# Consecutive-edge tiles, a histogram in thirds shared with ScalarE, and the copy of x in pieces, in a graph network kernel

### What does this kernel compute?

```python
# x [100000, 64], src and dst [50000], the edges sorted by dst; _LN is the layer norm
deg = maximum(segment_sum(1, dst), 1)                                   # in-degree of each node
x = _LN(x + segment_max(x[src] * (w[src] * w[dst])[:, None], dst))      # w = deg ** -0.5; 0 without edges
x = _LN(x + segment_sum(x[src], dst) @ W_lin.T + b_lin + x @ W_rot.T + b_rot)
def sage(x, s, d, W, b):                                                # divides by the out-degree of s
    agg = segment_sum((x / maximum(segment_sum(1, s), 1)[:, None])[s], d)
    return concatenate([x, agg], axis=1) @ W + b
y = relu(sage(x, src, dst, W1, b1))
y = relu(sage(y, dst, src, W2, b2))
y = sage(y, [src, dst], [dst, src], W3, b3)                             # both directions
x = _LN(x + y)
h = x
for l in range(3):
    m = relu(h[src] @ W_pool[l] + b_pool[l])
    h = h @ W_self[l] + segment_max(m, dst) @ W_neigh[l] + bias[l]      # 0 without edges
    if l < 2: h = relu(h)
return _LN(x + h)
```

### What does the change do?

Tile j of a group now holds the 128 consecutive edges j*128 to j*128 + 127. The host's arrays are as before; the destination indices are turned on the chip by TensorE before the first gather, and the source indices and the end-of-segment marks after the histogram. An edge's row in the edge tables moves with it, and `src_own` is computed to match. The histogram splits a node number by 384 instead of 128: two compares of 384 and one of 262 on VectorE, and for the source side a Sign activation of 262 on ScalarE, whose results are cumulative steps that are differenced once at the end. The products are six matmuls of 262 instead of four of 392. The copy of x into XH is issued a piece at a time behind each store of XA, with the loads of the weights between them, instead of all ahead of the stores. The write of XH's last columns no longer waits for the copy, and VectorE instead of ScalarE moves its tiles out of PSUM. The reciprocals of the out-degree counts are taken per edge at the start of l1.

```diff
+THIRD = 3 * P
+H3 = -(-HI // 3)
...
-        hot_lo = [[sb(f"hot_lo{k}{b}", [P, P], BF16) for b in two] for k in two]
-        hot_hi = [[sb(f"hot_hi{k}{b}", [P, HI], BF16) for b in two] for k in two]
-        count_up = sb("count_up", [P, HI], F16)
+        hot_lo = [[sb(f"hot_lo{k}{b}", [P, THIRD], BF16) for b in two] for k in two]
+        hot_hi = [[sb(f"hot_hi{k}{b}", [P, H3], BF16) for b in two] for k in two]
+        count_up = sb("count_up", [P, THIRD], F16)
...
+        flat_n = [a[:, :, :].rearrange("p j d -> p (j d)") for a in (*nrows, *nres)]
+        drow_f, srow_f, next_rows = flat_n[0][0:GROUPS, :], flat_n[1][0:GROUPS, :], flat_n[5][0:GROUPS, :]
+        steps_n = [flat_n[2 + m][:, 0:H3] for m in range(3)]
...
-        def in_order(ap):
-
-            return ap.rearrange("c (q j) -> c j q", j=ET)
+        def tile_of(ap, j):
+
+            return ap[:, j * P:(j + 1) * P]
...
+            sp.dma_start(drow[:, :], dst_rows).then_inc(drow_in, 16)
...
-            with sp.Fori(0, GROUPS) as i:
-                sp.dma_start(xh_rows[i][:, 0:D], x_rows[i]).then_inc(xh_out, 16)
...
+            def store_masks():
+                paced(sp, sp_pace, (masks_ready, 1))
+                sp.dma_start(same_d, same[:, :]).then_inc(masks_out, 16)
+                sp.dma_start(far_d, far[:, :]).then_inc(masks_out, 16)
...
+            for a in GROUP_LIST:
                 paced(sp, sp_pace, xa_in.after("xa", a))
                 sp.dma_start(edge_rows("XA")[a.n], rrows[a.q][:, :, :].rearrange("p j d -> p (j d)")).then_inc(
                     xa_out.sems[a.q], 16)
...
-            run_skewed(sp, ((0, store_x),))
...
+                sp.dma_start(xh_rows[a.n][:, 0:D], x_rows[a.n]).then_inc(xh_out, 16)
+                if a.n == 1:
+                    load_stacks()
...
+                if a.n == 13:
+                    store_masks()
...
+            paced(sp, sp_pace, (srow_ready, 1))
+            sp.dma_start(src_d, drow[:, :]).then_inc(src_stored, 16)
...
-                        sp.dma_start(src_row[q][:, :], src_tiles[at].to_broadcast([P, EG])).then_inc(
+                        sp.dma_start(src_row[q][:, :], src_d[span(at, 1), :].to_broadcast([P, EG])).then_inc(
...
-            pool.wait_ge(dst_in, 16)
+            pool.wait_ge(dst_idx, 1)
...
-                                            bass.IndirectOffsetOnAxis(edge_i[1][:, c:c + 1], 0)).then_inc(
+                                            bass.IndirectOffsetOnAxis(edge_i[2][:, c:c + 1], 0)).then_inc(
...
+            pe.wait_ge(drow_ready, 1)
+            for j in range(ET):
+                last = T.transpose(bank[7][:, j * GROUPS:(j + 1) * GROUPS], tile_of(drow_f, j), eye[0:GROUPS, 0:GROUPS])
+            last.then_inc(dst_turned, 1)
...
+            for k in range(6):
...
                     pe.wait_ge(hot_ready, 2 * i + b + 1)
+                    pe.wait_ge(step_ready, 2 * i + b + 1)
                     for k in two:
-                        for h in two:
-                            last = T.matmul(bank[2 * k + h][:, 0:HALF], hot_lo[k][b][:, :],
-                                            hot_hi[k][b][:, h * HALF:(h + 1) * HALF], start=False, stop=False,
-                                            skip_group_check=True)
+                        for m in range(3):
+                            last = T.matmul(bank[3 * k + m][:, 0:H3], hot_lo[k][b][:, m * P:(m + 1) * P],
...
+            pe.wait_ge(srow_ready, 1)
+            for j in range(ET):
+                last = T.transpose(bank[2][:, j * GROUPS:(j + 1) * GROUPS], tile_of(srow_f, j), eye[0:GROUPS, 0:GROUPS])
+            last.then_inc(src_turned, 1)
...
-                            last = T.transpose(in_order(bank[b][0:width, :])[:, j, :], stack[q][:, j, 0:width], eye[:, :])
+                            last = T.transpose(tile_of(bank[b][0:width, :], j), stack[q][:, j, 0:width], eye[:, :])
...
-                        a = key[b][:, :].rearrange("c (q j) -> c q j", j=ET)
                         for j in range(ET):
-                            last = T.matmul(bank[3 + b][:, j * D:(j + 1) * D], a[:, :, j], stacked[p.w][:, :],
+                            last = T.matmul(bank[3 + b][:, j * D:(j + 1) * D], tile_of(key[b], j), stacked[p.w][:, :],
                                             start=True, stop=True)
...
-                        last = T.matmul(bank[3 + b][:, j * P:(j + 1) * P], in_order(hid_t[b][:, :])[:, j, :],
+                        last = T.matmul(bank[3 + b][:, j * P:(j + 1) * P], tile_of(hid_t[b], j),
...
-                        last = T.matmul(bank[2][:, j * D:(j + 1) * D], in_order(back[b][:, :])[:, j, :], w, start=True,
+                        last = T.matmul(bank[2][:, j * D:(j + 1) * D], tile_of(back[b], j), w, start=True,
...
+            act.wait_ge(dve_chain, 2)
+            with act.Fori(0, GROUPS) as i:
+                for j in range(ET):
+                    c = i * ET + j
+                    act.wait_ge(hot_used, c + 1)
+                    A.activation(hot_hi[0][j % 2][:, :], count_up[:, 0:H3], ACT.Sign,
+                                 bias=hi_f[0][:, span(c, 1)]).then_inc(step_ready, 1)
...
-            for k in two:
-                for h in two:
-                    last = A.copy(deg[k][:, h * HALF:(h + 1) * HALF], bank[2 * k + h][:, 0:HALF])
+            for m in range(3):
+                n = len(range(m, HI, 3))
+                last = A.copy(deg[1][:, m::3], bank[3 + m][:, 0:n])
             last.then_inc(act_chain, 1)
+            for m in range(3):
+                last = A.activation(steps_n[m], bank[m][:, 0:H3], ACT.Copy, scale=0.5)
+            last.then_inc(steps_copied, 1)
...
-            act.wait_ge(xh_out, 16 * GROUPS)
...
-                act.wait_ge(pe_chain, 3 + k)
-                A.copy(info_t[:, k, :, :].rearrange("h l f -> h f l"),
-                       bank[k % 2][0:HT, :].rearrange("h (f l) -> h f l", f=INFO)).then_inc(info_ready, 1)
...
+                link(V.tensor_scalar(shifted[:, :], shifted[:, :], 683.0, None, ALU.mult))
+                link(V.tensor_scalar(shifted[:, :], shifted[:, :], 11, None, ALU.arith_shift_right))
                 link(V.tensor_copy(hi_f[k][:, :], shifted[:, :]))
+                link(V.scalar_tensor_tensor(out=lo_f[k][:, :], in0=hi_f[k][:, :], scalar=-float(THIRD),
+                                            in1=edge_i[k][:, :], op0=ALU.mult, op1=ALU.add))
+            link(V.tensor_scalar(hi_f[0][:, :], hi_f[0][:, :], -1.0, 0.5, ALU.mult, ALU.add))
+            dve.wait_ge(dst_turned, 1)
+            V.tensor_copy(edge_i[2][:, :].rearrange("p (g j) -> p j g", j=ET),
+                          bank[7][:, 0:COLS].rearrange("p (j g) -> p j g", j=ET)).then_inc(dst_idx, 1)
...
-                        V.tensor_scalar(hot_lo[k][j % 2][:, :], count_up[:, 0:P], lo_f[k][:, span(c, 1)], None,
+                        V.tensor_scalar(hot_lo[k][j % 2][:, :], count_up[:, :], lo_f[k][:, span(c, 1)], None,
                                         ALU.is_equal)
-                        last = V.tensor_scalar(hot_hi[k][j % 2][:, :], count_up[:, :], hi_f[k][:, span(c, 1)],
-                                               None, ALU.is_equal)
-                    last.then_inc(hot_ready, 1)
+                    V.tensor_scalar(hot_hi[1][j % 2][:, :], count_up[:, 0:H3], hi_f[1][:, span(c, 1)], None,
+                                    ALU.is_equal).then_inc(hot_ready, 1)
...
-            link(V.tensor_scalar(field[1][:, :], deg[0][:, :], 1.0, None, ALU.max))
-            link(V.reciprocal(field[1][:, :], field[1][:, :]))
-            link(V.tensor_tensor(field[2][:, :], deg[0][:, :], deg[1][:, :], ALU.add))
-            link(V.tensor_scalar(field[2][:, :], field[2][:, :], 1.0, None, ALU.max))
-            link(V.reciprocal(field[2][:, :], field[2][:, :]))
-
...
+            for m in range(3):
+                n = len(range(m, HI, 3))
+                link(V.tensor_tensor(field[1][:, m + 3::3], steps_n[m][:, 1:n], steps_n[m][:, 0:n - 1], ALU.subtract))
+                link(V.tensor_tensor(field[1][:, m:m + 1], steps_n[m][:, 0:1], steps_n[m][:, H3 - 1:H3], ALU.add))
+            link(V.tensor_tensor(field[2][:, :], field[1][:, :], deg[1][:, :], ALU.add))
...
+            link(V.tensor_scalar(count_i, field[3][:, :], -1.0, None, ALU.add))
+            link(V.tensor_scalar(node_i, count_i, 9, 9, ALU.arith_shift_right, ALU.logical_shift_left))
+            link(V.tensor_copy(field[3][:, :], node_i))
+            link(V.tensor_scalar(node_i, count_i, P - 1, 2, ALU.bitwise_and, ALU.logical_shift_left))
+            link(V.tensor_tensor(field[3][:, :], field[3][:, :], node_i, ALU.add))
+            link(V.tensor_scalar(node_i, count_i, 7, ET - 1, ALU.arith_shift_right, ALU.bitwise_and))
+            link(V.tensor_tensor(field[3][:, :], field[3][:, :], node_i, ALU.add))
+            link(V.tensor_scalar(field[3][:, :], field[3][:, :], float(NODES_PAD), None, ALU.add))
...
+            for k in range(7):
```

(166 more changed lines are left out.)

71 lines of the change are left out of this document (24 added, 47 removed).

### What does the profiler show before the change?

How to read it: one execution, slowest core, us unless ns; L and a number is a source line. 1 busy time by engine, 2 the same in 40 slices (tenths; PEclk the granted TensorE clock), 3 DMA queues, 4 the chain that set the end, 5 groups by cost and what they waited for, 6 DMA issues and landing times.

```text
span 7130.1 us, 118700 instructions
## 1 busy us (share of the span) xinstructions
PE 5074.1 (71%) x23375; PEld 3611.9 (51%) x23375; DVE 3967.3 (56%) x9517; ACT 2173.5 (30%) x4524; POOL 4671.0 (66%) x4342
## 2 busy tenths in 40 slices
PE   7740588788899877777687776555898998999000
PEld 2210588788566644444455554444455555777000
DVE  9960599788344454444344342899444444999000
ACT  0000355455333311111111111344555555555000
POOL 1476777677655366666566666776676776766677
PEclk9975688888899966666788887555999999888555
DMA  9569577676666544444566664899776776888111
GB/s 114 79 49 54 159 212 212 185 208 197 169 178 177 164 74 64 67 67 66 97 122 120 120 119 82 247 269 268 200 210 198 206 210 191 246 246 243 55 46 41
DMA packets 1434116, 1074.60 MB, mean 151 GB/s; under 512 B 906154, under 2 KB 1087752, under 8 KB 1434021
## 3 DMA queue, kind: packets, MB, share of 16 engines
q1 hardware_dynamic: 1107636, 930.80, 45.8%
q0 software_dynamic: 225920, 141.24, 15.4%
q10 hardware_dynamic: 100464, 1.61, 2.4%
HBM read 710.63 MB, written 390.84 MB: 154 GB/s over the span
## 4 chain that ended last, share of the span: by engine, by line
POOL 42%; issue 19%; DMA 14%; PE 10%; DVE 8%; SPq 4%; ACT 1%; DVEq 1%; POOLq 0%; ACTq 0%
POOL stack L647 15%; POOL V L639 7%; POOL T L639 6%; POOL got L647 6%; DMA T<-summed,idx_sum 5%; DMA V<-summed,idx_sum 4%; POOL wide_rows L610 4%; POOL out_rows L627 4%; PE bank L812 3%; SPq L478 2%; PE bank L823 2%; PE bank L756 2%; DVE nres L1334 1%; PE bank L733 1%; DVE key L1397 1%
## 5 line engine op out<-in xcount | busy, mean ns | idle before, releaser
L733 PE MATMUL bank<-eye,stack 128*128 128x128 f32 x2744 | 512.1, 318 | 745.5 <-DVE stack L1212 238.7
L1397 DVE TENSOR_TENSOR_SCAN key<-side,key,bank 64x512 f32<-64x512 f32 x686 | 869.8, 1268 | 281.9 <-PE bank L832 251.1
L647 POOL DMA_INDIRECT stack<-G,idx_src_own x784 | 760.3, 970 | 320.8 <-issue 257.4
L647 POOL DMA_INDIRECT stack<-T,idx_src_own x784 | 749.2, 956 | 294.6 <-issue 294.3
L639 POOL DMA_INDIRECT V<-summed,idx_sum x392 | 632.8, 1614 | 394.9 <-ACT summed L996 276.4
L639 POOL DMA_INDIRECT T<-summed,idx_sum x392 | 618.9, 1579 | 372.7 <-ACT summed L996 247.2
L733 PEld LDWEIGHTS bank<-eye,stack 128*128 128x128 f32 x2744 | 368.2, 167 | 833.6 <-issue 831.8
L1253 DVE TENSOR_TENSOR_SCAN back<-side,back,bank 64x512 f32<-64x512 f32 x196 | 249.1, 1271 | 942.7 <-PE bank L719 930.5
L859 PE MATMUL bank<-wide,brows 128*68 128x512 f32 (+7 forms) x1568 | 722.3, 626 | 0.0
L610 POOL DMA_INDIRECT wide_rows<-in_x,edge_i x392 | 381.2, 973 | 362.4 <-DMA XA<-wide_rows 246.9
L945 ACT ACTIVATE wide_n<-bank 128x512 f32<-128x512 f32 x686 | 412.0, 601 | 603.0 <-PE bank L743 590.9
(11 more groups left out here) (227 smaller groups left out, 10782.8 us busy)
## 6 DMA issues: line engine op xcount, KB each, us to landing
side<-same_d SPq DMA_DIRECT2D x784, 128.0 KB
T<-nres SPq DMA_DIRECT2D x294, 256.0 KB
nrows<-T SPq DMA_DIRECT2D x294, 256.0 KB
src_rows<-in_src_tiles SPq DMA_DIRECT2D x196, 256.0 KB, 4.0
shared<-T SPq DMA_DIRECT2D x196, 256.0 KB
G<-nres SPq DMA_DIRECT2D x196, 256.0 KB
nrows<-G SPq DMA_DIRECT2D x196, 256.0 KB
T<-res SPq DMA_DIRECT2D x294, 128.0 KB
```

The source lines that it names most:

```text
L647: pool.indirect_dma_start(into[q][:, j, 0:w], None, table[p.fwd], bass.IndirectOffsetOnAxis(idx_all[p.fwd_idx][:, cols[j]], 0)).then_inc(g ...
L733: last = T.transpose(in_order(bank[b][0:width, :])[:, j, :], stack[q][:, j, 0:width], eye[:, :])
L1397: V.tensor_tensor_scan(key[b][0:D, :], side[q][:, :], a, key[1 - b][0:D, EG - 1:EG], p.agg[0], p.agg[1]).then_inc(s["agg_ready"].sem, 1)
```

### How long did it take before?

| what | before |
|---|---|
| time, median of 3 runs | 7099.09 us (7092.33 to 7107.06) |
| profiled execution: its own time, span | 7131.8 us, 7130.1 us |
| TensorE busy, mean granted clock | 5074.1 us (71%), 0.784 |
| VectorE, ScalarE, GpSimd busy | 3967.3, 2173.5, 4671.0 us |
| end of the histogram's last column | 439 us |
| write of XH's last four columns, issued | 474 to 611 us |
| last gather of setup, first of l0 | 752.3, 760.8 us |

### What did the forecast say?

Setup was taken as bound by GpSimd's gathers, l2a by TensorE: 7099 - 175 (setup) - 85 (l2a) - 25 (l3c) - 10 (other phases) + 5 (reciprocals) = about 6810 us, range 6730 to 6900.

### What happened to the run time?

Run time went down by 3.2%.

The changed kernel takes 6867.78 us (median; 6861.2 to 6875.85) against 7095.71 us before in the same rounds: a ratio of 0.9681, 95% interval 0.9669 to 0.9693, or 228 us less.

The account below looks back on a forecast made before the run.

Parts of the forecast that it names:

- The setup: Phase before l0, bound by GpSimd's gather loop: forecast to end near 580 us instead of 757, -175 us.
- The step on the gathers: Setup: the gather loop runs from about 15 us, copy pieces filling its gaps; 392 gathers at 1.27 us end near 510 us.
- The step that failed: Setup's histogram: VectorE's column falls from 1.02 to 0.68 us, taken as 0.85 with the hand-over, ending near 350 us.
- The column write of XH: Setup: the write was to start near 380 us instead of 474.
- that overlap: Setup: column write lasts 140 to 180 us, sharing engines with copies and stores, slowing the gather loop to perhaps 7.5 us a group.
- l2a: TensorE-bound phase, 6.43 us a group: contiguous weight loads save about 0.9 us on each of 98 groups, -85 us.
- The saving per matmul: l2a: eight strided matmuls take 2.03 us, eight contiguous 1.16 us, about 0.9 us a group.
- l3c: Phase where VectorE is nearly as full as TensorE: contiguous weight loads were to give -25 us.
- The phases l0 and l1: Bound by the gathers; with l3a, l3b, r1 and r2 forecast at -10 us in all.
- the reciprocals moved to l1: Count reciprocals return at l1, forecast to cost +5 us.
- r1 and r2: Phases bound by scatter-adds; within the -10 us forecast together with l0, l1, l3a and l3b.
- all the other phases: l0, l1, l3a and l3b, bound by gathers, and r1 and r2, bound by scatter-adds: -10 us in all.

### Why was the prediction right in its total and wrong in some of its terms?

**The main cause.** The kernel went from 7095.7 to 6867.8 us, 228 us less, and the largest part is one operand. In l2a, which TensorE bounds, the weight loads of the hidden-row matmuls read 128 consecutive float32 instead of every fourth. Eight of these matmuls take 1.09 us instead of 2.03 us. With that single stride put back in the changed kernel it took 6985.7 us instead of 6867.8 us, 118 us more, and l2a took 699 us instead of 579 us. In rounds in which the kernel before took 7088.8 us, the whole splits into 118 us for this stride, 24 us for the other strides of the tile order, and 79 us for the rest, chiefly the setup. The Trainium skill (SBUF — State Buffer, the note on SBUF "cachelines") says that consecutive accesses to one line of 16 bytes run at full bandwidth and that each access that crosses to a new line pays a penalty. A stride of four float32 is 16 bytes, so by that note a strided load pays at each element; the trace agrees, with a mean weight load in this matmul of 327 ns strided and 191 ns contiguous.

**The setup.** The prediction took 175 us off it; l0's first gather came 109 us earlier between the two profiles, and with all strides of the tile order put back the rest of the change gained 79 us by timing. The step on the gathers was right: freed from the copy of x they ran at 80 per 100 us from the start, and the last was issued at 515 us where "near 510" was said. With the copy in pieces alone put into the old kernel (and the column write no longer waiting for it), the time fell by 91 us to 6998.3 us and l0 began at 642 us, so that is where the setup's gain comes from. The copy and the gathers share the DMA engines at a busy share of 0.49.

**The step that failed** is that the histogram would end near 350 us, since VectorE's work per column was to fall from 1.02 to 0.68 us. It gave ScalarE's share of the work no price. VectorE's work fell, but the histogram ended at 485 us, later than the 439 us of before. ScalarE's activation function table was loaded anew in each pass of its loop: 98 loads of 1.28 us, with TensorE waiting up to 1.4 us behind them, so that four columns took 4.70 us. With the loop written out there was one load, four columns took 3.73 us, the histogram ended at 387 us, and the kernel took 6821.3 us, 40 to 46 us less (the two were timed in different rounds). The Trainium skill (ScalarE activation tables: per-element evaluation and per-set limits, "Table sets in the compiler and the runtime") says that the back end places the loads block by block; 98 loads in a loop of 98 passes and one without the loop agree with that, though the loop holds one function only. Of the remaining 37 us of the miss, some 31 were a mis-sized column: 0.93 us instead of 0.85, 392 times, as its six matmuls alone take 0.82 us.

**What the failed step cost.** The column write of XH was forecast to start near 380 us, under the last gathers; it started at 514 us, when they were done, and l0 waited for it until 652 us. With the loads gone it began 98 us earlier, but shared the DMA engines with gathers and copy and took 185 us until l0 began instead of 138 us. So about half of the histogram's lead came back as contention. The prediction had allowed for that overlap (a write of 140 to 180 us); what was missing was the early histogram.

**l2a.** The mechanism and the phase were right, the size was low: -85 us forecast, about -118 to -124 us measured. The saving per matmul was read rightly (0.9 us a group), but the group was sized at full clock from one sample (6.43 us). Over 400 us the strided kernel averages 6.83 us a group at a mean granted clock of 0.95, the contiguous one 5.57 us at 1.00. In the strided l2a, with TensorE busy 91% of the time, the granted clock falls to half (1.2 of 2.4 GHz) again and again for two to four microseconds, at 2002 and at 2029 us for instance; in the contiguous l2a, busy 89%, its mean is 1.00. Windows of 400 us show the same in each kernel of this case, 0.95 with the stride and 1.00 without it. So the lost clock was a second cost of the strided loads; from these means I estimate it at 0.34 of the 1.26 us a group.

**The rest.** For l3c 25 us were forecast and 7 to 14 are seen: it takes 602.8 to 606.6 us in the three traces with strided loads there and 592.6 to 596.1 us in the three with contiguous ones. TensorE's busy time fell from 190 to 170 us in 200, but VectorE was busy 187 us of them before and 189 after, so little was left to gain. A window of l3c, before and after (busy PE, PEld, DVE, ACT, POOL; clock, DMA share, GB/s):

```profile
6100.00:6300.00 200.00, 190.33 (x884) 151.44 (x883) 186.79 (x372) 107.82 (x238) 136.10 (x136) 0.84 0.84 244
```

```profile
5850.00:6050.00 200.00, 169.69 (x904) 126.19 (x902) 189.29 (x380) 110.79 (x244) 139.43 (x139) 0.84 0.85 248
```

The phases l0 and l1 were rightly left out, as GpSimd's gathers bound them, and the reciprocals moved to l1 cost nothing that shows (l0 and l1 together: +0.7 us instead of +5). Of the 25 us by which r1 and r2 were shorter between the profiles, some 19 are of the profiled run of before: the old code in the kernel with the copy alone takes 1947.7 us there. The 6 us that are left to the new code, with 1941.7 us, are within the 10 us forecast for all the other phases.

So the total of 6810 us was 58 us too low, inside its range of 6730 to 6900 us, and in part by luck: the gain of the setup was taken 65 to 95 us too large and that of l3c 11 to 18 us, against some 35 us too little for l2a. The tile order's strides outside the hidden rows are worth 24 us together by timing (7009.6 against 6985.7 us); 7 to 14 of them are in l3c, and the place of the others is left open.

### What carries over to other kernels?

- An engine that is relieved in a loop shows the next one: before an activation moves into a ScalarE loop, look for ACT_TABLE_LOAD rows inside it. Here one in each pass made four columns take 4.70 us instead of 3.73, and writing the loop out removed it.
- Compare the same matmul with a strided and a contiguous operand in the rows (here 2.03 against 1.16 us for eight), and expect the gain only in the phase that TensorE bounds; take the group's time as a mean over many groups with the granted clock of that stretch.
- A long transfer issued in front of an ordered queue can stop a whole loop behind it. Cut into pieces between the loop's own stores, it fits into the idle DMA time; the next thing to ask is which chain then ends last.

### What was not expected of the hardware?

- A loop on ScalarE with a single activation function loads its table once per pass: 98 loads of 1283 ns, one when written out.
- Eight weight loads read with a stride of 16 bytes add 0.94 us at full clock, yet four transposes that write PSUM take 0.63 us in l2a with that same stride (before, the first line) and without it (after, the second):

```profile
1903.79 0.63 PE L733 MATMUL bank<-eye,stack 128*128 128x128 f32 x4 [0.80 <-DVE stack L1215]
```

```profile
1904.27 0.63 PE L786 MATMUL bank<-eye,stack 128*128 128x128 f32 x4 [0.63 <-DVE stack L1297]
```

- A write of 100,352 pieces of 16 bytes, 1.6 MB in all, takes 138 us from its issue until l0 can begin, which is 12 GB/s, with little beside it. It sets the end of the setup in every kernel that has the copy in pieces.
- In l2c the granted clock is 0.50 before and after, and there the stride costs nothing that shows. The weight loads of l2c as groups (count, busy us, mean ns), first before (strided), then after (contiguous):

```profile
L773 PEld LDWEIGHTS bank<-stack_w,key 128*128 128x128 f32 x759 | 184.3, 327 | 40.4 <-issue 40.4
```

```profile
L825 PEld LDWEIGHTS bank<-stack_w,key 128*128 128x128 f32 x754 | 167.9, 328 | 40.8 <-issue 40.8
```

In l1, at a mean clock of 0.82 and 0.80, the same pair is 327 and 237 ns. So a strided load takes 327 ns at either clock, a contiguous one 191 ns in l2a at 1.00 and 328 ns here at 0.50: in these rows the stride costs only where the clock is high.
